# Edge search in windows of 192 nodes, five sets, one operation a step, and node rows turned first

**Trace summary.** How to read it: one execution, slowest core, us unless ns; L and a number is a source line. 1 busy time by engine, 2 the same in 40 slices (tenths; PEclk the granted TensorE clock), 3 DMA queues, 4 the chain that set the end, 5 groups by cost and what they waited for, 6 DMA issues and landing times.

```text
span 1714.5 us, 47976 instructions
## 1 busy us (share of the span) xinstructions
PE 1583.3 (92%) x14455; PEld 1503.0 (88%) x14455; DVE 1537.7 (90%) x6604; ACT 1235.8 (72%) x2893; POOL 1045.4 (61%) x1095
## 2 busy tenths in 40 slices
PE   0079999999999999999987999999999999999995
PEld 0069999899999999999987999999999999999995
DVE  5989999999998888888886999999999999999996
ACT  1036666666666666666665888888888888888886
POOL 6366666666666666666636665666566666666661
PEclk9999999999999999999998999999999999999998
DMA  4135555555555555555546877778787778777874
GB/s 96 21 94 176 178 176 178 159 174 178 176 169 168 177 173 172 176 177 176 178 131 180 246 237 242 241 240 243 237 245 238 244 238 242 242 239 241 243 240 141
DMA packets 216389, 330.87 MB, mean 193 GB/s; under 512 B 30446, under 2 KB 198640, under 8 KB 216359
## 3 DMA queue, kind: packets, MB, share of 16 engines
q1 hardware_dynamic: 181671, 259.50, 47.3%
q0 software_dynamic: 34688, 71.06, 16.4%
HBM read 227.42 MB, written 103.02 MB: 193 GB/s over the span
## 4 chain that ended last, share of the span: by engine, by line
PE 75%; DVE 16%; issue 4%; DMA 2%; ACT 1%; POOL 1%; SPq 1%; DVEq 1%; POOLq 0%
PE ps_z L560 17%; PE ps_u L536 13%; PE ps_z L567 12%; PE ps_x L519 8%; PE ps_e L527 6%; PE ps_g L514 6%; PE ps_e L547 6%; PE ps_e L528 5%; DVE squares L932 3%; DVE packed L844 2%; DVE largest L838 2%; PE ps_e L544 2%; DVE x_part L905 1%; DVE onehot L913 1%; DMA all_next_i<-in_dst_dram 1%
## 5 line engine op out<-in xcount | busy, mean ns | idle before, releaser
L435 POOL DMA_INDIRECT gathered<-in_x_dram,edge_idx x524 | 510.1, 974 | 310.0 <-PE ps_g L514 149.7
L435 POOL DMA_INDIRECT gathered<-h_dram,edge_idx x524 | 495.0, 945 | 306.0 <-PE ps_g L514 146.2
L560 PE MATMUL ps_z<-wp,act_t 128*128 128x128 f32 x3144 | 437.9, 276 | 0.2
L560 PEld LDWEIGHTS ps_z<-wp,act_t 128*128 128x128 f32 x3144 | 393.6, 192 | 0.8 <-ACT act_t L655 0.8
L536 PE MATMUL ps_u<-x_part,wl_part 128*128 128x384 f32 x1572 | 369.4, 370 | 5.1 <-DVE x_part L905 5.1
L567 PE MATMUL ps_z<-msg_part,onehot 128*128 128x128 bf16 x4716 | 349.5, 220 | 0.1
L677 ACT ACTIVATE y_out<-y_sum,shift,rinv 128x128 f32<-128x128 f32 x786 | 344.2, 494 | 0.9 <-DVE shift L984 0.9
L567 PEld LDWEIGHTS ps_z<-msg_part,onehot 128*128 128x128 bf16 x4716 | 308.6, 98 | 6.7 <-issue 0.4
L536 PEld LDWEIGHTS ps_u<-x_part,wl_part 128*128 128x128 f32 x1572 | 283.8, 190 | 19.6 <-DVE x_part L905 6.0
L905 DVE TENSOR_TENSOR x_part<-ps_x,x_part 128x384 fp32r<-128x384 f32 x524 | 265.8, 549 | 17.7 <-ACT x_part L640 17.5
L653 ACT ACTIVATE msg_part<-ps_e 128x256 bf16<-128x256 f32 x262 | 100.4, 383 | 191.6 <-PE ps_e L547 191.6
(11 more groups left out here) (126 smaller groups left out, 2148.0 us busy)
## 6 DMA issues: line engine op xcount, KB each, us to landing
x_in<-in_x_dram SPq DMA_DIRECT2D x131, 384.0 KB
h_dram<-y_out SPq DMA_DIRECT2D x131, 384.0 KB, 2.5
x_in<-h_dram SPq DMA_DIRECT2D x131, 384.0 KB
res_in<-in_x_dram SPq DMA_DIRECT2D x131, 384.0 KB
out_dram<-y_out SPq DMA_DIRECT2D x131, 384.0 KB
gathered<-in_x_dram,edge_idx POOLq DMA_INDIRECT x524
gathered<-h_dram,edge_idx POOLq DMA_INDIRECT x524
all_src_i<-in_src_dram SPq DMA_DIRECT2D x1, 488.3 KB
```

What stands on the lines that cost most here:

```text
L435: nc.gpsimd.indirect_dma_start(out=gathered[:, slot, k, :], out_offset=None, in_=IN[L.n], in_offset=bass.IndirectOffsetOnAxis(ap=edge_idx[ ...
L560: nc.tensor.matmul(ps_z[0:PN, s, t * C:(t + 1) * C], act_t[:, slot, at:at + PN], wp[:, n, :], start=(t == 0), stop=False)
```

**Timings so far.**

| what | before |
|---|---|
| time, median of 3 | 1716.62 us |
| profiled execution, time / span | 1716.41 / 1714.5 us |
| TensorE busy | 1583.3 us (92%) |
| VectorE busy | 1537.7 us (90%) |
| ScalarE busy | 1235.8 us (72%) |
| GpSimd busy | 1045.4 us (61%) |
| DMA | 330.87 MB, 193 GB/s |
| chain that ended last | PE 75%, DVE 16%, issue 4%, DMA 2% |

**Task.**

```python
def _edgeconv(x, src, dst, wa, ba, g, be, rm, rv, wb, bb):
    x_i = x[dst]
    x_j = x[src]
    m = jnp.concatenate([x_i, x_j - x_i], axis=-1)
    m = jax.nn.relu(m @ wa.T + ba)
    m = (m - rm) * (g * jax.lax.rsqrt(rv + BN_EPS)) + be
    m = m @ wb.T + bb
    return jax.ops.segment_sum(m, dst, num_segments=x.shape[0])
...
h = _edgeconv(x, src, dst, w1a, b1a, g1, be1, rm1, rv1, w1b, b1b)
h = jax.nn.relu(h)
h = h / jnp.maximum(jnp.linalg.norm(h, axis=-1, keepdims=True), NORM_EPS)
return _edgeconv(h, src, dst, w2a, b2a, g2, be2, rm2, rv2, w2b, b2b)
...
x = _layernorm(x + _L0_gnn_ref(x, edge_index, ...), axis=-1)
```

**Patch.** A window now belongs to 192 nodes (half of a half) and has 400 edges; a set of 128 partitions covers 64 halves, so there are five sets. Ten rounds find at most 80 edges of each. The two lists of a half, one ahead from the front and one reversed from the back, are added by two matmuls that select even and odd partitions. A window is loaded by one index instead of six. Floats are no longer made of the integers by ScalarE. The check of the whole edge list, and all searches but the first, are spread over the steps of layer 0, one operation a step, and VectorE's steps of layer 0 are written out instead of looped. Node rows of a layer's steps 0 and 1 are loaded and turned ahead of the gathered rows.

```diff
-WROWS = 6
-WIN = ROW * WROWS
+PARTS = 2
+SUBH = SUB // PARTS
+ROUNDS = 10
+CAP = 8 * ROUNDS
+UNIT = 25
+WIN = 400
+FLAG = 1 << 17
...
 # SyncE: ahead of the list check's loads
+            load(layers[0], 0, 0)
+            load(layers[0], 1, 1)
...
 # SyncE: end of layer 0
+                if L.n == 0:
+                    sp.wait_ge(L["xt_ps"], STEPS * HALVES)
+                    sp.wait_ge(L["stored"][0], loads(0))
+                    load(layers[1], 0, 0)
+                    sp.wait_ge(L["stored"][1], loads(1))
+                    load(layers[1], 1, 1)
...
 # GpSimd
+            def load_windows(s):
+                pool.wait_ge(win_idx_made, s + 1)
+                pool.sem_inc(windows_begun, 1)
+                for units, win in ((dst_units, win_dst_i), (src_units, win_src_i)):
+                    nc.gpsimd.indirect_dma_start(
+                        out=win[:, s, :], out_offset=None, in_=units,
+                        in_offset=bass.IndirectOffsetOnAxis(ap=win_idx[:, s:s + 1], axis=0),
+                    ).then_inc(win_loaded[s], 16)
+            load_windows(0)
+            load_windows(1)
...
                     gather(i, i % 2)
+                    if L.n == 0 and i in (8, 10, 12):
+                        load_windows(i // 2 - 2)
...
 # TensorE
+            def turn_found(s):
+                pe.wait_ge(found_made, 2 * s + 2)
+                for k in range(2):
+                    to = ps_x[:, k, SUB:SUB + SET_WINS]
+                    nc.tensor.matmul(to, ahead[:, k, :], ident[:, 0::PARTS], start=True, stop=False)
+                    last = nc.tensor.matmul(to, back[:, k, :], ident[:, 1::PARTS], start=False, stop=True)
+                last.then_inc(found_turned, 1)
...
                 def step(i, slot):
-                    turn(i + 1, 1 - slot)
-                    node_products(i, slot, 0)
-                    first_products(i + 1, 1 - slot)
+                    turn_edges(i + 1, 1 - slot)
...
+                    if exists(i, 1):
+                        turn_nodes(i + 1, 1 - slot)
+                        node_sums(i, slot, 0)
+                    edge_sums(i, slot, 0)
+                    edge_first_products(i + 1, 1 - slot)
+                    node_first_products(i + 1, 1 - slot)
...
                     message_products(i + 1, 1 - slot)
-                    node_products(i, slot, 1)
+                    if exists(i, 1):
+                        node_sums(i, slot, 1)
+                    edge_sums(i, slot, 1)
-                turn(0, 0)
-                first_products(0, 0)
+                if n == 0:
+                    pe.wait_ge(index_made, 4)
+                turn_nodes(0, 0)
+                if n == 0:
+                    pe.wait_ge(wl_made, 1)
+                node_first_products(0, 0)
+                turn_nodes(1, 1)
+                if n == 0:
+                    pe.wait_ge(wp_made, 1)
+                    pe.wait_ge(v_split, 1)
+                node_sums(0, 0, 0)
+                node_sums(0, 0, 1)
+                turn_edges(0, 0)
+                edge_first_products(0, 0)
+                if n == 0:
+                    pe.wait_ge(v_moved, 48)
                 message_products(0, 0)
...
 # ScalarE
-            act.wait_ge(all_loaded, 64)
-            for ints, floats in ((all_src_i, all_src), (all_dst_i, all_dst), (all_next_i, all_next)):
-                nc.scalar.activation(floats[:], ints[:], ACT.Copy).then_inc(all_as_floats, 1)
...
 # VectorE
+            def take_max(s, r):
+                dve.wait_ge(taken[s], 2 * r + 1)
+                dve.sem_inc(rounds_begun, 1)
+                V.max(found[:, s, 8 * r:8 * r + 8], packed[:, s, :].bitcast(F32)).then_inc(taken[s], 1)
+            def take_out(s, r):
+                dve.wait_ge(taken[s], 2 * r + 2)
+                V.match_replace(packed[:, s, :].bitcast(F32), found[:, s, 8 * r:8 * r + 8],
+                                packed[:, s, :].bitcast(F32), 0.0).then_inc(taken[s], 1)
...
+            def between(i):
+                if i < 3:
+                    mark_rows(i + 2)
+                elif i == 4:
+                    for s in range(2, SETS):
+                        place_windows(s)
+                s, at = i // SET_STEPS + 1, i % SET_STEPS
+                if s < SETS:
+                    if 4 <= at < 7:
+                        pack(s, at - 4)
+                    elif 7 <= at < 7 + 2 * ROUNDS:
+                        r = (at - 7) // 2
+                        take_max(s, r) if at % 2 == 1 else take_out(s, r)
+                    elif at == 27:
+                        unpack(s)
+                    elif at == 28:
+                        fill_tables(s)
+                    elif at == 29:
+                        left_over(s)
+                if SET_STEPS <= i < SET_STEPS + 4:
+                    check_all(i - SET_STEPS)
+                elif 2 * SET_STEPS <= i < 2 * SET_STEPS + 2:
+                    check_all(i - 2 * SET_STEPS + 4)
+                elif i == LAST - 5:
+                    judge()
+                elif i == LAST - 4:
+                    choose_path()
...
+            for part in range(3):
+                pack(0, part)
+            for r in range(ROUNDS):
+                take_max(0, r)
+                take_out(0, r)
+            unpack(0)
...
+            V.memset(all_next_i[:], N).then_inc(next_cleared, 1)
...
-                        if finding and slot == 0:
-                            take_max(finding, i - found_by(finding - 1))
-                        if finding and slot == 1:
-                            take_out(finding, i - 1 - found_by(finding - 1))
+                        between(i)
...
-                    step(0, 0)
-                    pack_rest(2)
-                    step(1, 1)
...
+                    for i in range(LAST):
+                        step(i, i % 2)
```

More of the change, by code:

```diff
@@ L63, in gnn_kernel @@
     NSUB = STEPS * HALVES
-    SETS = -(-NSUB // 128)
+    SETS = -(-NSUB * PARTS // 128)
     LAST = STEPS - 1
[L66 to L69, removed]
+    assert E % ROW == 0 and C == 128 and STEPS % 2 == 1
+    assert SUBH + CAP + 1 <= WIN - ROW and (E - WIN) % UNIT == 0 and ROW % UNIT == 0
+    SET_STEPS = 128 // (HALVES * PARTS)
+    SET_WINS = 128 // PARTS
+    assert SETS == 5 and SET_STEPS == 32 and N <= FLAG
     OVERLAP = STEPS * STEP - N
@@ L134, in gnn_kernel @@
         packed = sb("packed", [128, SETS, WIN - 1], I32)
[L135 to L138, removed]
+        found = sb("found", [128, SETS, CAP])
+        found_i = sb("found_i", [128, 2, CAP], I32)
+        ahead = sb("ahead", [128, 2, SLOTS])
+        back = sb("back", [128, 2, SLOTS])
         edge_idx = sb("edge_idx", [128, NSUB // 2, 4], I32)
-        edge_loc = sb("edge_loc", [128, 128 * SETS])
+        edge_loc = sb("edge_loc", [128, NSUB + 8])
         x_in = sb("x_in", [PN, 2, HALVES, TILES * C])
@@ L312, in _, with load @@
                                  allow_slow_non_contiguous=True).then_inc(weights_loaded, 16)
+            def load(L, i, slot):
+                if exists(i, 2):
+                    sp.wait_ge(L["xt_ps"], (i - 1) * HALVES)
+                sp.dma_start(x_in[:, slot, :, :], rows_of(IN[L.n], i)).then_inc(L["x_loaded"][slot], 16)
+            load(layers[0], 0, 0)
+            load(layers[0], 1, 1)
+            sp.wait_ge(v_split, 1)
+            for k in range(3):
+                sp.dma_start(v_rows[k:k + 1, :, :], v_part[0:1, k, :, :]).then_inc(v_moved, 16)
             sp.wait_ge(next_cleared, 1)
@@ L470, in _, with count_rows @@
         def _(pe):
-            pe.wait_ge(rows_below, 1)
-            for s in range(SETS):
+            def count_rows(s):
+                pe.wait_ge(rows_below, s + 1)
+                at = ps_g[:, s:s + 1] if s < 2 else ps_x[:, 0, SUB + s:SUB + s + 1]
                 for c in range(8):
-                    last = nc.tensor.matmul(ps_g[:, s:s + 1], below[0:ERWS // 8, c, s * 128:(s + 1) * 128],
+                    last = nc.tensor.matmul(at, below[0:ERWS // 8, c, s * 128:(s + 1) * 128],
                                             ones_bf[0:ERWS // 8, 0:1], start=(c == 0), stop=(c == 7))
-            last.then_inc(rows_counted, 1)
+                last.then_inc(rows_counted, 1)
+            count_rows(0)
+            count_rows(1)
             pe.wait_ge(weights_loaded, 16 * 16)
@@ L484, in _, with sum_faults, turn_edges @@
             last.then_inc(w_turned, 1)
+            def turn_found(s):
[5 more added lines that the diff above has]
+                last.then_inc(found_turned, 1)
+            def sum_faults():
+                pe.wait_ge(faults_counted, 1)
+                nc.tensor.matmul(ps_x[0:1, 0, SUB:SUB + 2 + 2 * SETS], ones_f[:], faults[:], start=True,
+                                 stop=True).then_inc(found_turned, 1)
+            turn_found(0)
             pe.wait_ge(v_made, 1)
             for n in range(2):
-                last = nc.tensor.matmul(ps_u[0:1, n, 0:C], bn_t[:, n:n + 1], wb_t[:, n, :], start=True, stop=True)
```

(152 more changed lines are left out.)

198 lines of the change are left out of this document (89 added, 109 removed).

**Effect.** The edit saved 2.8% of the run time.

The changed kernel took 1667.84 us (median of 4 runs, 1665.64 to 1669.95) against 1716.55 us before (4 runs, 1715.8 to 1716.78): a ratio of 0.9719, 95% interval 0.9704 to 0.9733, or 48.7 us less. The profiled execution took 1667.57 us with a span of 1665.7 us.

The account below looks back on a forecast made before the run. VectorE's serial prologue was taken to bound the start, TensorE the loop. Gains of 51 + 4 + 7 us less 5.5 us of costs gave 56.5 us saved, so 1660 us, range 1646 to 1676.

Parts of the forecast that it names:

- the main cause: Start of the kernel: the serial prologue on VectorE shrinks, so the second step's edges are turned 51 us sooner.
- two steps of the sum: At the start, 51 us saved up to the second step's edges; between the layers, 2 us from early node work.
- 2 + 7 - 1.5 - 4 = 3.5: Start and layer 0: 2 us node work, 7 us lighter search, against 1.5 us small matmuls and 4 us list loads.
- Packing near 17 us, lists turned near 34.5 us: Prologue on VectorE: packing begins near 17 us and takes 3.5, ten rounds of 1.3 us take 13, lists turned near 34.5.
- From there the second step's edges need about 15 us instead of 17: Start, from turned lists to the second step's edges: about 15 us instead of 17, so edges turned near 49.5 us.
- the 2 us forecast: Start of layer 0: node rows of two steps and first node sums done in the wait save 2 us more.
- 2 us between the layers: Start of layer 1: node work done in the wait, instead of following the gathers, saves 2 us.
- Some 7 us from the lighter search: Layer 0: the lighter search returns some 7 us of the early and transitional losses.
- less 1.5 for small matmuls: Cost set against the gains: 1.5 us of extra small matmuls.
- About 4 us: Start: 2 MB of edge lists load with the first row gathers, third step's node rows queued behind; costs about 4 us.
- The feared other side: Layer 0: instruction supply for VectorE's 130 written-out steps costs 1.5 us each, adding 143 us, near 1800; chance of slower 0.03.

**Why the prediction was right or wrong.**

The prediction said 1660 us (1646 to 1676) from 1716.6, with a gain of 56.5; measured were 1667.8 us and 48.7. The direction and the main cause were right, the time lies in the range, and two steps of the sum failed. By the profiled executions (48.8 us) these two cost 4.5 us (46.5 instead of 51) and 3.5 us (-1.5 instead of 2), and the rest of layer 1 another 1.0; what is left of layer 0 gave 1.3 us more than forecast (4.8 instead of 2 + 7 - 1.5 - 4 = 3.5), so part of the closeness is errors that cancel.

**Main cause.** The time came out of the serial start on VectorE, before the first rows can be gathered. The second step's edges are turned at 54.3 instead of 100.8 us, 46.5 of the 48.8 us by which the profiled spans differ (the first two of the parts below are measured by runs, the third is read from traces). Three parts of the change share it:

- The list check alone, taken out of the kernel before, gave 9.1 us (1707.67 us), although the chain showed an 18.8 us wait for the lists and 6.2 us of checking behind it. The prediction gave no price of its own to it.
- Loading a window by one index instead of six gave another 10.0 us (1697.66 us): the first set's windows had needed twelve gathers, one every 1.25 us, and packing started at 29.8 us without the check, and at 19.4 us with one index besides.
- What is left, 29.8 us down to the changed kernel, is mainly the shorter search, which was not put back alone. From packing to turned lists it is 44.6 us with windows of 750 edges and sixteen rounds, 18.9 us with 400 and ten, so 25.7 us by the traces: 20.9 from ten rounds of 1.40 instead of sixteen of 2.20 us, 4.6 from packing by six operations on rows half as long instead of nine, 0.3 from unpacking. Another 3.2 us is packing that starts at 16.2 instead of 19.4 us. Against it, the way from the turned lists to the second step's edges grew by 2.3 us, from 16.9 to 19.2; the remaining 3 us came behind these edges.

**Search and packing.** "Packing near 17 us, lists turned near 34.5 us" came out as 16.2 and 35.1. An operation over 399 elements, estimated at 0.58 us, took 0.57 to 0.63; a round, estimated at 1.3, took 1.40.

**"From there the second step's edges need about 15 us instead of 17" failed.** They needed 19.2 us, 4.2 more, and with the lists 0.6 us late the edges came 4.8 us later than the forecast 49.5. The prediction placed the node work of two steps inside the wait for the gathers as if it were free. It is not: TensorE waited 2.9 us in it for VectorE and ran it at little more than half its later pace (twelve matmuls in 2.90 us that take 1.60 later), so that it ended at 50.4 us, and the first edges stood behind it. With the node work put back behind the edges the first were turned at 46.3 us, but the second at 54.4, no sooner, since their gathers landed only then; that kernel took 1669.6 against 1668.0 us. Two limits meet there. Between these two kernels the node work in the wait was worth 1.7 us at the fourth step's edges (71.4 against 73.1 us), near the 2 us forecast, but against an execution of the changed kernel without a dip of the clock it was 4.7, so its size is not settled.

**"2 us between the layers" failed, in its sign.** The changed kernel lost 1.5 us there (42.3 against 40.8 us). With node work first TensorE is busy until 851.7 us, waits 6.7 us, and the clock falls to half near the end of the wait, at 856.4 us, so that two steps run on it (0.50 and 0.60), the second in 7.7 instead of 6.1 us. Before, 9.9 us of the half clock lay over no work at all. With 56 useless transposes in the wait the clock stayed at 1.00 and this piece took 39.5 instead of 42.5 us, 1.2 less than before the change; with the node work put back behind the edges it took 41.0. So the saved work was real, 1.2 of the 2 us forecast, and the clock took it back.

**"Some 7 us from the lighter search", less 1.5 for small matmuls,** came out as 4.8 us together with the node rows and the lists, but not by the pace. The pace of the loop did not change, as said: 5.98 us a step with and without a search, though VectorE had 8.3 us less to do in 116. From the fourth step to the end of layer 0 the gain was 0.4 us. Before, four steps with table building took 6.9 us more than 5.98 each, and the prediction counted on having part of this back. The changed kernel lost some 7 us over a dozen steps: each further set's turning of its lists adds 0.8 us, four times, and most of the rest falls in the steps of window counting and of the window gathers on GpSimd's queue. The chain of the changed kernel (start us, us, what) shows the worst of these:

```profile
120.79 0.94 POOL win_dst_i L434
121.74 0.30 issue
122.04 0.95 POOL win_src_i L434
...
127.12 4.31 DMA gathered<-in_x_dram,edge_idx
131.43 0.04 issue
131.47 0.66 PE ps_g L539 x4
```

Two window gathers go ahead of a step's rows, which land late, and that step takes 7.4 us. What was gained, 4.4 us, lies in the second and third steps: before, packing of the last set held VectorE 4.6 us in one step of 11.9 us, part of it at half clock.

**"About 4 us" for the lists loaded among the first rows** was of the right kind and, by the medians, too high. The third step's node rows landed 17.2 us after their issue, behind 1.5 MB of lists (not 2, as the prediction said); without the lists the kernel took 2.4 us less (1665.6 against 1668.0 us, with intervals that overlap). The Trainium skill, "DMA: Bandwidth & Descriptors", section "Two DMAs through the same engine are not ordered", says that descriptors in one queue of one DMA engine start in order. The trace agrees as far as it goes: the wait went when the lists went. That the lists took bandwidth from the rows would look the same; no run tells the two apart.

**The feared other side,** VectorE starved by its 130 steps written out, did not come: its steps in layer 0 kept 5.98 us. The last piece, from the fourth step of layer 1 on, took 1.0 us longer than before (788.1 against 787.1). It took 787.3 to 788.1 us in the profiled executions of the changed kernel and its variants, and 788.1 in the kernel before with only its start changed, so nothing shows that this microsecond belongs to the change.

**What to carry to other kernels.**

A wait at the end of a chain has others under it: price a removed wait by the next one that would end last, here 9 us for a wait and a check that looked like 25. In a loop that one engine sets, relief of another engine was worth nothing here except in the few steps where it had become the limit, although the chain that ended last ran through VectorE for 216 us of that loop before and for 6 after: an engine's share of the chain is no price. Work moved into a wait is free only if it ends before the wait does and does not shift where the clock falls; look at the granted clock of the steps behind the wait, before and after.

**What was not expected of the hardware.**

The half clock cost little or much by its place: before, most of it lay over an empty wait; after, over two working steps, where keeping the clock up was worth 3 us (39.5 against 42.5). Transposes of the identity without any use, 56 in 6.28 us, were enough to keep the granted clock at 1.00 across the wait. And one indirect gather of 750 or 400 consecutive elements from one index took GpSimd the same 0.95 us as one of 125: its cost on this engine was the number of gathers, not their size. The landing came somewhat later, 4.4 to 4.5 us after the issue with 750 elements and 2.7 to 3.6 with 125 (medians).
